# Scan items of a tuned kernel laid out by rows of thirteen slots, with a shorter prologue

**Trace summary.** The page is one execution under the profiler, slowest core; times in us unless marked ns, Lnnn a source line. Parts: engine busy times, 40 slices in busy tenths (PEclk is TensorE's granted clock), DMA queues, the critical chain, the costliest instruction groups (busy, mean ns, idle before and its releaser), DMA issues.

```text
span 845.4 us, 8613 instructions
## 1 busy us (share of the span) xinstructions
PE 688.2 (81%) x2970; PEld 303.1 (36%) x2970; DVE 586.6 (69%) x861; ACT 424.1 (50%) x593; POOL 80.3 (9%) x68
## 2 busy tenths in 40 slices
PE   1333877769888999889978899899979899898996
PEld 1111332323333335533333335533323334433344
DVE  3766767988876777767877967777787967435323
ACT  2443433367554754457564746276646444354533
POOL 2121100111001111100001112001010001000000
PEclk9976889679998999999999999999999999999998
DMA  5602150004040322024132132013303040133011
GB/s 141 221 0 75 48 139 13 13 14 112 26 101 25 88 68 70 14 63 99 32 96 64 48 88 62 15 49 100 81 20 75 3 99 26 50 75 76 1 38 50
DMA packets 64475, 52.39 MB, mean 62 GB/s; under 512 B 8240, under 2 KB 49456, under 8 KB 64432
## 3 DMA queue, kind: packets, MB, share of 16 engines
q1 hardware_dynamic: 55984, 47.64, 21.9%
q10 hardware_dynamic: 8448, 4.20, 1.8%
HBM read 22.33 MB, written 4.19 MB: 31 GB/s over the span
## 4 chain that ended last, share of the span: by engine, by line
PE 51%; DVE 28%; ACT 10%; issue 5%; DMA 2%; SPq 2%; ACTq 1%; DVEq 0%
PE mix_v L672 10%; DVE maxima L1298 7%; PE unit L582 7%; PE scratch L643 6%; PE unit L594 5%; PE unit L660 4%; PE unit L696 3%; PE unit L805 3%; DVE den L1196 3%; PE unit L702 2%; DVE den L1205 2%; DVE num L1187 2%; ACT recip L1021 2%; PE unit L709 2%; DMA x_res<-in_x 2%
## 5 line engine op out<-in xcount | busy, mean ns | idle before, releaser
L1298 DVE TENSOR_REDUCE maxima<-scratch 128x1 f32<-128x512 f32 x256 | 171.2, 683 | 54.8 <-PE scratch L643 52.1
L1013 ACT ACTIVATE probs<-unit 128x1024 f32<-128x1024 f32 x128 | 130.0, 1021 | 142.6 <-PE unit L660 139.3
L643 PE MATMUL scratch<-stack 96*128 96x512 f32 x256 | 137.7, 564 | 37.5 <-DVE maxima L1298 27.3
L672 PE MATMUL mix_v<-probs,v_sb 128*32 128x512 f32 x512 | 140.4, 629 | 10.4 <-ACT probs L1013 10.2
L675 PE MATMUL mix_s<-probs,sum_w 128*32 128x512 f32 x512 | 140.3, 629 | 0.0
L660 PE MATMUL unit<-stack 97*128 97x512 f32 x256 | 111.8, 523 | 2.3 <-ACT probs L1013 2.3
L643 PEld LDWEIGHTS scratch<-stack 96*128 96x128 f32 x256 | 50.4, 197 | 135.3 <-DVE maxima L1298 75.6
L527 POOL TENSOR_TENSOR num<-num,eu 128x512 f32<-128x512 f32 x32 | 44.4, 1389 | 565.1 <-DVE num L1222 565.1
L594 PE MATMUL unit<-wv_sb,h_all 128*128 128x512 f32 x128 | 70.3, 639 | 2.3 <-ACT sign_t L1073 2.3
L660 PEld LDWEIGHTS unit<-stack 97*128 97x128 f32 x256 | 46.6, 195 | 68.5 <-issue 55.6
L582 PE MATMUL unit<-h_all,wq_sb 128*128 128x512 f32 x112 | 62.6, 674 | 4.5 <-ACT x L952 4.5
(11 more groups left out here) (173 smaller groups left out, 1008.4 us busy)
## 6 DMA issues: line engine op xcount, KB each, us to landing
stack<-parts SPq DMA_DIRECT2D x192, 128.0 KB, 2.5
f_in<-in_fside_BxSxS SPq DMA_DIRECT2D x32, 256.0 KB, 2.9
x_in<-in_x SPq DMA_DIRECT2D x16, 256.0 KB, 3.4
x_res<-in_x SPq DMA_DIRECT2D x16, 256.0 KB, 2.8
out<-x ACTq DMA_DIRECT2D x16, 256.0 KB, 2.4
probs<-in_L_ffn_weight SPq DMA_DIRECT2D x1, 1024.0 KB, 5.6
wq_sb<-in_L_attn_Wq SPq DMA_DIRECT2D x1, 1024.0 KB, 6.8
wk_sb<-in_L_attn_Wk SPq DMA_DIRECT2D x1, 1024.0 KB, 8.7
```

Of the source, the lines that this page charges most:

```text
L643: nc.tensor.matmul(dst[:], head[:, 0, P * t:P * t + P], head[:, 1, :], start=True, stop=True).then_inc(full, 1)
L672: nc.tensor.matmul(mix_v[64 * pr + D * j:64 * pr + D * j + D, :], v_sb[:, t, D * h:D * h + D], probs[:, slot(g, s), j, :], start=(t == 0), ...
L1013: nc.scalar.activation(probs[:, slot(g, s)], use.mem[:], ACT.Exp, scale=SCALE).then_inc(use.free, 1)
L1298: nc.vector.tensor_reduce(maxima[:, g % 2, i:i + 1], use.mem[:], AX.X, ALU.max).then_inc(use.free, 1)
```

**Starting point.**

| what | value |
|---|---|
| median of 3 runs | 847.21 us |
| the profiled execution's own time, its span | 847.16 us, 845.4 us |
| TensorE (PE) busy | 688.2 us, 81% |
| VectorE (DVE) busy | 586.6 us, 69% |
| ScalarE (ACT) busy | 424.1 us, 50% |
| GpSimd (POOL) busy | 80.3 us, 9% |
| chain that ended last | PE 51%, DVE 28%, ACT 10%, issue 5% |
| granted TensorE clock, mean | 0.941 |

**Reference program.**

```python
h1 = bi_wkv(r=x, k=f, v=f, w1, u1)          # f is fside
#   ek = exp(min(k, 30)); ekv = ek * v
#   nf, df: scan forward over time of ekv, ek with a decay; nb, db: the same backward
#   num = nf + nb - ekv + euk * v; den = df + db - ek + euk; euk = exp(min(u + k, 30))
#   out = sigmoid(r) * num / max(den, 1e-8) * (0.8 + 0.2 * tf)
q, k, v = h1 @ Wq, h1 @ Wk, h1 @ Wv          # 16 heads
std = softmax(q k^T / sqrt(32)) v
dgsa = splat attention: w = (qa * amplitudes) ka^T / row sums, times v
#   qa, ka: (1-ds) exp(-dist2 inv) + ds exp(-perp2 inv) of 8 splats a head
x = x + ((1 - blend) * std + blend * dgsa) @ Wo
h2 = bi_wkv(r=x, k=f, v=f, w2, u2)
x = x + h2 @ (sign(Wf) * mean|Wf|)^T + bias
```

**Modification.** Each item gets a row of thirteen slots, one for each of its parts, in place of one start slot with fixed offsets. The prologue has 26 slots and six items, the three bodies have eight each, and the last body two. The forms, the splat sums, the second half of v and the scores of group 1 of batch 0 stand in the first body; the signs stand between the projected columns of the prologue, their transposes in the scratch banks. A third group is projected column by column into the banks of the mix. Constants of the gates come on ScalarE's queue; part of the setup goes from VectorE to ScalarE and GpSimd. The copy of the next group into high and low parts (the split) stands in a group's last step and not its fifth.

```diff
-Item = namedtuple("Item", "n second batch ct n_x start front")
-
-PROLOGUE, ENDING = 32, 8
+Item = namedtuple("Item", "n second batch ct n_x at")
+
+
+Plan = namedtuple("Plan", "front exps prepare fwd_den scale_den fwd_num scale_num back_den bonus back_num fold inverse quotient")
+
+PROLOGUE, ENDING = 26, 8
 BODY = S_ALL + ENDING
-FORWARD, BACK, FOLD, INVERSE, QUOTIENT = 1, 2, 3, 4, 6
-STARTS = (0, 4, 8, 13, 17, 22, 26, 31)
+
+
+FIRST_ITEMS = 6
+BEFORE = [(-4, -3, -1, 0, 1, 1, 2, 2, 3, 4, 3, 4, 5)] * FIRST_ITEMS
+WITHIN = [(-2, -2, 0, 0, 1, 1, 2, 2, 1, 3, 3, 4, 5), (2, 3, 4, 4, 5, 5, 6, 6, 5, 8, 8, 9, 10),
+          (5, 6, 6, 8, 9, 9, 10, 10, 9, 11, 12, 13, 14), (10, 12, 13, 14, 15, 16, 17, 17, 16, 18, 19, 20, 21),
+          (15, 16, 17, 17, 18, 20, 21, 21, 20, 22, 24, 25, 26), (22, 22, 24, 24, 25, 25, 26, 26, 25, 27, 28, 29, 30),
+          (27, 28, 29, 30, 31, 32, 33, 33, 32, 34, 34, 35, 37), (34, 34, 36, 36, 37, 37, 38, 38, 37, 39, 39, 40, 42)]
+AT_LAST = [(-2, -2, 0, 1, 2, 2, 3, 3, 4, 5, 6, 7, 8), (22, 23, 24, 25, 26, 26, 27, 27, 28, 29, 30, 31, 33)]
...
-    starts = [4 * k for k in range(2 * NT)] + [PROLOGUE + BODY * b + s for b in range(B - 1) for s in STARTS]
+    plans = [[4 * n + k for k in row] for n, row in enumerate(BEFORE)]
+    for b in range(B):
+        plans += [[slot_of(b, k) for k in row] for row in (WITHIN if b < B - 1 else AT_LAST)]
+    plans[0][:2] = plans[1][:2] = (-1, -1)
     items, n_x = [], 0
-    for n, start in enumerate(starts):
+    for n, row in enumerate(plans):
         second, batch = kinds[n // NT]
-        items.append(Item(n, second, batch, n % NT, n_x, start, starts[n - 1] + FOLD if n else -1))
+        items.append(Item(n, second, batch, n % NT, n_x, Plan(*row)))
...
-def begun(slot, later):
-
-    return [item for item in ITEMS if item.start + later == slot]
+def doing(slot, part):
+
+    return [item for item in ITEMS if item.at[Plan._fields.index(part)] == slot]
...
-WINDOWS = [[(4, 6), (10, 6), (16, 5), (21, 5), (26, 6)]] + [[(2 + 6 * k, 6) for k in range(G + 1)]] * (B - 2) + [[]]
+    return doing(slot, "front")
+
+
+WINDOWS = [[("v", 0, 1, 0, 4), ("qk", 1, 0, 8, 5), ("qk", 1, 1, 13, 5), ("qk", 1, 2, 18, 5), ("qk", 1, 3, 23, 4), ("v", 1, 0, 27, 5)]]
+WINDOWS += [[("qk", b + 1, g, 7 + 5 * g, 5) for g in range(G)] + [("v", b + 1, 0, 27, 5)] for b in range(1, B - 1)] + [[]]
+
+
+FORMS_AT, KEYS_AT, KV_AT = (4, 6), 15, 16
...
+    if b == g == 0:
+        first = 1
+    elif g == 0 or (b == B - 1 and g == G - 1):
+        return []
+    if not first <= step <= last:
         return []
...
+def splats_at(b, g):
+
+    return ((), (), (0, 1, 2), (3,))[g] if b == 0 else (g,)
...
-        N_CONST = 12
+        N_GATE, N_CONST = 5, 7
...
+                    if item.n >= 2:
+                        before = scratch_use("f", item.n - 2)
+                        sp.wait_ge(before.full, before.before + 1)
+                        sp.sem_inc(sp_passed, 1)
...
                             pe.wait_ge(max_moved, 16 * (b * G + g + 1))
                         scores_turned(b, g, s)
-                        turn_inputs(slot_of(b, now))
                         if s == STEPS - 1 and turned_ahead(b, g):
                             turn_maxima(b, g + 1)
 
                         tiles = score_tiles(b, g, s)
-                        for i in tiles[:2]:
+                        early = 0 if fronts(slot_of(b, now)) else 2
+                        for i in tiles[:early]:
                             score_tile(b, g + 1, i)
                         if s >= 1:
                             mix_values(b, g, s - 1)
-                        for i in tiles[2:3]:
+                        for i in tiles[early:early + 1]:
                             score_tile(b, g + 1, i)
-                        k, products, _ = window_at(b, now)
-                        if k == G:
-                            project_v(b + 1, 0, products=products)
-                        elif k is not None:
-                            project_qk(b + 1, k, products)
-                        for i in tiles[3:]:
+                        use, products, _ = window_at(b, now)
+                        if use and use[0] == "v":
+                            project_v(use[1], use[2], products=products)
+                        elif use:
+                            project_qk(use[1], use[2], products)
+                        for i in tiles[early + 1:]:
                             score_tile(b, g + 1, i)
+                        if b == 0:
+                            if now in FORMS_AT:
+                                splat_forms(0, FORMS_AT.index(now))
+                            if now == KEYS_AT:
+                                turn_keys(0)
+                            if now == KV_AT:
+                                splat_values(0)
+                        if s < STEPS - 1:
+                            turn_inputs(slot_of(b, now + 1))
                     mix_values(b, g, STEPS - 1)
-                    splat_mix(b, g)
-                ends = [slot_of(b, S_ALL + k) for k in range(ENDING)]
-                turn_inputs(ends[0])
+                    for h in splats_at(b, g):
+                        splat_mix(b, h)
+                    if g < G - 1:
+                        turn_inputs(slot_of(b, (g + 1) * STEPS))
...
             def project_column(c):
+
                 pe.wait_ge(h1_done, c + 1)
-                for g in range(2):
+                for g in range(3):
                     for side, w in enumerate((wq_sb, wk_sb)):
-                        mm = nc.tensor.matmul(uses[g].mem[:, side, :], w[:, c, P * g:P * g + P], h1_of(0)[:, c, :],
+                        dst = uses[g].mem[:, side, :] if g < 2 else (mix_v, mix_s)[side][:]
+                        mm = nc.tensor.matmul(dst, w[:, c, P * g:P * g + P], h1_of(0)[:, c, :],
                                               start=(c == 0), stop=(c == NT - 1))
                     if c == NT - 1:
-                        mm.then_inc(uses[g].full, 1)
-
-            for k in range(-1, 19):
+                        mm.then_inc(uses[g].full if g < 2 else spare_full, 1)
+
+            def turn_signs(i):
+                pe.wait_ge(signs_done, 1)
+                dst, full = take_scratch("signs", i)
+                for o in range(NT):
+                    mm = nc.tensor.transpose(dst[:, P * o:P * o + P], wf_nat[:, o, P * i:P * i + P], ident[:])
+                mm.then_inc(full, 1)
+
+            for k in (-1, 0):
                 turn_inputs(k)
...
-                for item in begun(k, QUOTIENT):
-                    if item.ct == 0:
-                        pe.wait_ge(w_qk_in, 32)
-                        for g in range(2):
-                            take_unit("qk", 0, g)
-                    project_column(item.ct)
-            project_qk(0, 2)
-            turn_inputs(19)
+            pe.wait_ge(dirs_scaled, 1)
+            for j in range(2):
+                mm = nc.tensor.transpose(mix_v[0:D, P * j:P * j + P], dirs_sb[:, j, :], ident[:])
+            mm.then_inc(dirs_turned, 1)
+            turn_inputs(4)
+            pe.wait_ge(w_qk_in, 32)
+            pe.wait_ge(blocks_filled, 3 * HG)
+            for g in range(2):
+                take_unit("qk", 0, g)
+            project_column(0)
+            turn_inputs(8)
+            project_column(1)
+            turn_inputs(12)
+            turn_signs(0)
+            turn_signs(1)
+            project_column(2)
+            turn_inputs(16)
+            project_column(3)
+            turn_signs(2)
+            turn_signs(3)
             project_qk(0, 3)
-            turn_inputs(20)
             pe.wait_ge(w_vo_in, 32)
             pe.wait_ge(ones_set, 1)
-            turn_inputs(21)
 
             def first_tiles(n):
                 score_tile(0, 0, 2 * n)
                 score_tile(0, 0, 2 * n + 1)
-                if n % 2:
-                    turn_inputs(22 + n // 2)
 
             project_v(0, 0, first_tiles)
+            turn_inputs(24)
             turn_maxima(0, 0)
-            turn_inputs(26)
-            splat_forms(0, 0)
-            splat_forms(0, 1)
-            turn_inputs(27)
-            pe.wait_ge(signs_done, 1)
-            signs = probs[:, 0:2].rearrange("p a b c -> p (a b) c")
...
-            project_v(0, 1, lambda n: score_tile(0, 1, 6 + n))
-            turn_inputs(30)
-            turn_keys(0)
-            splat_values(0)
-            for i in range(SM_N - 2, SM_N):
-                score_tile(0, 1, i)
-            turn_maxima(0, 1)
-            turn_inputs(31)
+            pe.wait_ge(spare_read, 2)
...
+            with nc.allow_non_contiguous_dma(reason="columns of constants, once"):
+                act.dma_start(recip[:, 0:B * TD], cond.rearrange("b (o d) -> o (b d)", o=1).to_broadcast([P, B * TD])).then_inc(gates_in, 16)
+                for j, (w_, u_) in enumerate(((w1, u1), (w2, u2))):
+                    act.dma_start(w_col[:, 4 * j:4 * j + 4], w_.rearrange("(t p) -> p t", p=P)).then_inc(gates_in, 16)
```

(150 more changed lines are left out.)

554 lines of the change are left out of this document (267 added, 287 removed).

**Predicted.** The prediction took a serial chain to bound the kernel ahead of the first attention group and TensorE to bound the first body between 200 and 260 us. Its terms, 847 - 71 + 27 + 4, gave 807 us; it predicted 808, range 786 to 832.

**Outcome.** Run time went down by 3.8%.

The changed kernel takes 818.75 us, the median of 4 runs (815.34 to 831.54), against 849.03 us for the kernel before beside it: a ratio of 0.9624, 95% interval 0.9573 to 0.9675, so about 30 us faster. The run of 831.54 us fell in the chip's slower state and does not enter the ratio. The profiled execution of the changed kernel has a span of 819.0 us, 26.4 us less than before.

A forecast was written before the change was run, and what follows sets the result against it.

The forecast's parts named there:

- The prologue is bound by a serial chain, not by an engine: Ahead of the first attention group: neither engine binds; four scan items follow one another in 64 us, 16 us each.
- the gating constants and less setup on VectorE: Prologue: constants come first on a second queue, for a start near 10 us; setup leaves VectorE, for 12 us an item.
- First scans near 10 us: Prologue: the first scan item starts its vector work near 10 us, where it was 19.04 us.
- 12 us an item, the fourth column near 58 us: Prologue: closer overlap and less VectorE setup give 12 us an item; fourth column of h1 near 58 us, 25 us earlier.
- 48 us from the fourth column to the forms: Late prologue: 54 us shrinks to 48, as two of eight items go later and one group's maxima run in one stretch.
- the forecast start of attention, 106 us: End of prologue: the first body starts near 106 us, 71 us earlier, with the 137 to 177 us stretch moved out.
- The moved stretch costs 27 us in the first body and frees 40: The 137 to 177 us stretch, less the signs, leaves the prologue and costs about 27 us in the TensorE-bound first body.
- Two items in the last body cost 4 us: Last body: VectorE is idle half the time, so two moved items cost only 4 us, for their transposes.
- The rows and later splits cost the bodies little: Bodies: ScalarE's 139.3 us wait for scores shows room for the rows of slots; later splits cost little.
- The sum: Whole kernel: 847 less 71 saved ahead of the first body, plus 27 and 4 given back, is 807 us.

**Why the prediction came out near, and where its steps were off.**

**The main cause of the measured outcome.** The kernel got about 30 us faster (818.75 us against 849.03, ratio 0.9624) mainly because the inputs of the next scan item are now turned on TensorE ahead of the column of projections and not behind it. Behind it they closed a loop: column of h1, its matmuls, transposes, ScalarE's copy and exponentials, scans, next column. With the inputs put back behind the columns, with them ScalarE's copies and the move of the first stack, and nothing else, the kernel took 843.02 us, ratio 0.9934, and attention started at 130.7 us in place of 106.9. That is 24 us of the 70 us by which the prologue got shorter; the bodies gave 44 us of these 70 back. The 24 us hold in the presence of a third group projected with each column, which makes the loop longer when the inputs stand behind it.

**The prologue is bound by a serial chain, not by an engine:** right. In the kernel before, ScalarE sat idle 7.39 us until transposes that had run behind a column's matmuls, and VectorE 5.82 us until ScalarE. But the forecast named the gating constants and less setup on VectorE as the levers, and closer overlap of the items only in general. With the first two and all the rest of the change in place and only the inputs behind the columns, only 0.7% of the time was saved. That the place of the inputs would be the lever stood nowhere in the forecast.

**First scans near 10 us:** off by 3 us, and the gain did not arrive. The first vector work of an item comes at 12.93 us after the change and at 19.04 before, but the first column of h1 at 32.47 against 33.49 us: norms, gates, directions and decays stand between the scans of the first item. Only 1 us of a 6 us head start was left.

**12 us an item, the fourth column near 58 us:** mis-sized. The columns came 13 us apart and the fourth at 71.28 us, 11.6 us earlier than before and not 25. Of the 13.3 us that it missed 58 us by, 2.9 lie at the start; 7.5 in the first item, which took 19.5 us from its first vector work to its column and not 12; and 2.8 in the three others. So the first item was the large miss, and the pace behind it nearly right.

That pace is set by a loop through VectorE, GpSimd and ScalarE. VectorE is busy in 31.27 of the 38.81 us from the first column to the fourth; for each column it waits 1.2 us for GpSimd and 0.9 to 1.1 us for ScalarE, which had itself waited 5.1 to 5.8 us for GpSimd. The timeline after, around the second column:

```profile
43.89 1.99 POOL L565 TENSOR_TENSOR num<-num,sig 128x512 f32<-128x512 f32 x1
45.97 0.60 ACT L970 ACTIVATE sig<-scratch 128x512 f32<-128x512 f32 x1 [5.82 <-POOL num L565]
...
46.47 0.58 ACT L973 COPY kt_sb<-scratch 128x512 f32<-128x512 f32 x1
...
47.13 0.72 ACT L996 ACTIVATE den<-den,decays 128x511 f32<-128x511 f32 x1
...
47.88 1.23 DVE L1309 TENSOR_TENSOR_SCAN den<-decays,den 128x512 f32<-128x512 f32 x1 [1.14 <-ACT den L996]
```

ScalarE can't write the gate of a later item until GpSimd has read that of an earlier one out of the same buffer, 5.82 us of idle time, and the scaling that the next backward scan needs stands behind that in ScalarE's program. The Trainium skill, PSUM — Partial Sum Buffer, section "Engine vs sequencer instructions", says that the queues of ScalarE, VectorE and GpSimd are strictly first in, first out; by that rule the scaling can't pass the gate and the copy, and the trace agrees: it starts at 47.13 us, behind both. What the loop would take with less on GpSimd no run tested.

**48 us from the fourth column to the forms:** off by 12 us the other way; the same stretch, from the fourth column to the first attention step, took 35.6 us (71.28 to 106.9). The forecast counted items and maxima there and missed the queue. Of the 18.6 us that this stretch got shorter (54.25 to 35.6), 3.8 lie ahead of the split of group 0, 6.3 between the split and its move, and 8.6 behind it; only the middle part has a cause that the rows show. Before, the stack of group 0 was split at 92.96 us, but SyncE first issued two loads of inputs, which waited until ScalarE had read item 5 (the sixth), and began to move the stack at 101.26 us:

```profile
92.96 0.67 DVE L1250 CAST parts<-qk 128x1024 fp32r<-128x1024 f32 x1
...
93.66 2.17 DVE L1252 TENSOR_TENSOR parts<-qk,parts 128x1024 fp32r<-128x1024 f32 x1
...
100.23 0.37 SPq L393 DMA_DIRECT2D f_in<-in_fside_BxSxS  x1
...
101.26 14.33 SPq L434 DMA_DIRECT2D stack<-parts  x15
```

After, item 5 was turned before the last column, and the move began 2.0 us after the split:

```profile
77.49 0.69 DVE L1374 CAST parts<-qk 128x1024 fp32r<-128x1024 f32 x1
...
79.53 7.71 SPq L467 DMA_DIRECT2D stack<-parts  x12
```

So the forecast start of attention, 106 us, was met (106.9) by luck: two errors cancelled, the columns 13 us too early and the rest 12 us too long.

**The moved stretch costs 27 us in the first body and frees 40:** nearly right in cost. With that stretch alone put back, the first body took 191.1 us and not 220.8, so it costs 29.7 us there. But put back, it took only 33.7 us of prologue and not 40, so that the move is worth 3 us by the spans or 8 us by the ratios, which is hardly clear of noise.

**Two items in the last body cost 4 us:** no cost. The last body took 114.9 us after and 115.2 before; VectorE's busy time in its 75 us of attention rose from 29 to 50 us, in time that had been idle.

**The rows and later splits cost the bodies little:** this step failed for the rows and held for the splits. The second and third body grew by 4.3 and 6.6 us, and their endings alone grew by 5.5 and 4.9 us; over three bodies the endings went from 56.5, 56.7 and 56.4 us to 62.2, 62.2 and 61.3, 16 us in all, more than what separates the forecast 808 us from 818.75. The forecast took ScalarE's waits for scores as room for the rows, but in an ending TensorE's score tiles wait for VectorE's row maxima and its last matmuls for VectorE's gated parts, and scans stood in between. Before, one item's product stood between the product of the affinities and that of the gate, which start 1.5 us apart:

```profile
538.18 0.69 DVE L1293 TENSOR_TENSOR aff<-aff,squares 128x512 f32<-128x512 f32 x1 [0.51 <-ACT squares L986]
538.79 0.74 DVE L1238 SCALAR_TENSOR_TENSOR h_all<-num,decays,den 128x512 f32<-128x512 f32 x1
539.68 1.23 DVE L1330 TENSOR_TENSOR ratio<-ratio,probs 128x1024 f32<-128x1024 f32 x1
```

After, a scan and another product of an item stand there too, and the two start 3.2 us apart:

```profile
503.75 0.69 DVE L1424 TENSOR_TENSOR aff<-aff,squares 128x512 f32<-128x512 f32 x1 [0.38 <-ACT squares L1085]
504.36 1.22 DVE L1304 TENSOR_TENSOR_SCAN num<-decays,num 128x512 f32<-128x512 f32 x1
505.50 0.67 DVE L1326 SCALAR_TENSOR_TENSOR kt_sb<-eu,kt_sb 128x512 f32<-128x512 f32 x1
506.08 0.74 DVE L1362 SCALAR_TENSOR_TENSOR h_all<-num,decays,den 128x512 f32<-128x512 f32 x1
506.97 1.23 DVE L1463 TENSOR_TENSOR ratio<-ratio,probs 128x1024 f32<-128x1024 f32 x1
```

With the item offsets and the ending's order of before together the endings took 57.2 to 57.7 us again; with the offsets alone 58.5 to 60.6, with the order alone 62.1 to 63.5. None of these moved the whole beyond its interval (817.21, 822.28 and 819.87 us): with the offsets of before the attention parts grew, that of the first body from 158.6 to 167.0 us with both and all three by 3.0 to 3.9 us with the offsets alone. So the rows and the later place of the scan work in an ending lengthen the endings together, but that they cost the kernel anything as a whole is not shown. With the splits in the fifth step the kernel took 822.89 us, so the later splits cost nothing that the runs show.

**The sum.** The forecast added up 71 us saved in the prologue and 31 us given back; the spans show 70.1 saved and 43.7 given back. So the span fell by 26.4 us where 40 were forecast, and the term that was too small is the price in the bodies: 6 us more than forecast in the first, 11 us more in the second and third together, 4 us less in the last.

What stays open: of the 46.3 us that the prologue still saves with the inputs behind the columns (177.0 to 130.7), about 34 us are the moved stretch; the other 12 (maxima in one run, constants, a third group projected with the columns) were not taken apart. Only the kernel with the inputs behind the columns is clear of the whole change by its interval; those of the five others overlap with it.

**What to carry to other kernels.**

Where a serial chain runs through an in-order engine, look for work that the next round needs and that stands behind this round's result: putting eight transposes ahead of the column made the span 20.7 us shorter (839.7 to 819.0), while moving a half-idle stretch of 34 us into a dense body made it 3.0 us shorter. Before moving work, find its price in the new place by what waits there, not by its busy time: 21.6 us of matmuls cost 29.7 us. An even layout can lengthen a stage's end (here, with a changed order of the work in it, by 5 to 6 us each), where another engine waits for each result of the engine that got the work.

**What the runs showed of the hardware.**

GpSimd and VectorE held each other up. The timeline after, at the fifth item:

```profile
80.49 1.20 DVE L1300 TENSOR_TENSOR_SCAN den<-decays,den 128x512 f32<-128x512 f32 x1
80.65 2.10 POOL L560 TENSOR_TENSOR num<-num,kt_sb 128x512 f32<-128x512 f32 x1 [9.49 <-DVE num L1292]
...
81.61 2.23 DVE L1304 TENSOR_TENSOR_SCAN num<-decays,num 128x512 f32<-128x512 f32 x1
...
84.60 1.27 POOL L565 TENSOR_TENSOR num<-num,sig 128x512 f32<-128x512 f32 x1 [1.85 <-ACT sig L1008]
```

GpSimd's sum, begun inside a scan, took 2.10 us, against 1.26 us for the same sum at 108.10 us and 1.27 us for the product above, both with VectorE idle; the scan issued while it ran took 2.23 us, against 1.20 for the one before it. The times fit taking turns: the sum ends 1.1 us after the first scan, the second scan 1.1 us after the sum. The Trainium skill, SBUF — State Buffer, section "Who interferes with whom", says that a VectorE instruction with two SBUF inputs contends with a GpSimd instruction that reads SBUF, and calls contention for the ports that they share an exclusive lock; these rows agree, for scans. It lies in the loop of the columns: both GpSimd steps took about 2 us for the second to the fourth column.
